# Order of ScalarE's evictions and exps, and the slots of one weight conversion, in a two-layer cross-attention kernel

## The chip, the cores and the metric

The kernel runs on one core of a Trainium2 chip. The metric is the device time of one execution in microseconds, here the median of three runs. Matrix products run on TensorE (PE in the profile), elementwise work on ScalarE (ACT), VectorE (DVE) and GpSimd (POOL); SyncE (SP) issues nearly all transfers.

## The reference, cut to what matters

Two transformer layers on `x` of 4 x 512 x 512 (batch, rows, features), 16 heads of 32. The first layer has masked self attention, cross attention to `ctx` and an MLP; the second has cross attention with a key mask and an MLP. Each attention block is, with the layer norm of its input ahead of it:

```python
q = ln_out @ w_q + b_q
k, v = split(encoder_states @ w_kv + b_kv)
scores = einsum('bhqd,bhkd->bhqk', q, k) / sqrt(HD)
scores = scores * mask - 10000.0 * (1.0 - mask)
probs = softmax(scores)
ctx = merge_heads(einsum('bhqk,bhkd->bhqd', probs, v))
x = x + ctx @ w_co + b_co
```

All is float32. The linear products are made as three products of a high and a low part (`hi*hi + hi*lo + lo*hi`), so each weight and each activation is first split: ScalarE writes the high part `w_hi` (line 1219), GpSimd or VectorE the rest `w_lo` (lines 587, 977).

## The kernel before, in words

The work is cut into 28 **units**: one block (self, cross, two MLP halves, keys, two MLP halves) of one batch entry. Units 0 to 3 are self attention, 4 to 7 cross attention, 16 to 19 the second layer's attention ("keys"); the rest are MLP halves. Attention units 0 to 7 form one chain, 16 to 19 another; units 0 and 16 open a chain, 7 and 19 end it.

An attention unit has 16 **slots** `s`. In each, a **quad** of four heads of one 128-row query tile goes through the pipeline. TensorE's order in a slot, written out in its `attention_slot`, is: the scores of this quad (line 856); the products with `v` of the quad two slots back (line 871); then four times a transpose of one probability tile of the quad one slot back (line 833) with a quarter of the slot's **linear job** (lines 730 to 732) behind it; then, in some slots, the transposes of the reciprocals (line 841) and of input tiles of the next unit (line 825). `jobs_in` names the linear job of each slot: slots 0 to 3 and 8 to 9 the rest of this unit's `q` and `k`, slots 4 to 7 the output product of the unit before (`o`), slots 10 to 15 `v`, `k` and `q` of the next unit. Slots 10 to 15 of units 7 and 19 have none.

Every slot's job goes into the same PSUM bank (a second one only where a slot has two jobs). So the first matmul of a slot's job waits in `bank_clear` until the job of the slot before has been evicted. ScalarE evicts `q`, `k` and `v` (`evict`, lines 1174 and 1179), VectorE the `o` jobs. 136 slots of the kernel open with an eviction of ScalarE.

ScalarE's order in a slot is written out too. The exps of the last two tiles of a quad are deferred into the next slot, so a slot begins with them (line 1193), then come the eviction of the job of the slot before, `context_high` (line 1211) and `weight_high` (line 1219) where there are any, two copies of transposed tiles (line 1187), a third exp, a copy, the fourth exp, a copy, and at the end the reciprocals (line 1203) and the staging of input tiles (lines 1158, 1162). `exponent` waits for a row minimum of VectorE, `copy_item` for a transpose, `evict` for the last matmul of its job (`a_done`). In slot 13 one input tile stands amid the slot (`amid`): TensorE's transpose of it waits for GpSimd's normalisation (line 597), and ScalarE stages it ahead of the third exp.

`highs_in` says in which slots weights are converted: ScalarE makes `w_hi`, GpSimd `w_lo` at the end of its own slot, and SP issues the load one slot earlier, at the end of its slot, behind that slot's other transfers. The first cross unit (`u == B`, unit 4) converts the cross output weights (phase 1, slot 3) piece by piece in slots 8 to 11. They are first used by the `o` jobs of slots 4 to 7 of unit 5. Unit 3 converts other weights, two pieces a slot, in its slots 9 to 12.

VectorE's slot is: mask the scores (line 997, not for keys), then four row minima (line 1019, or 1013 for keys) with low parts of tiles, of the context and statistics between them. GpSimd's slot is: high parts of tiles, a normalisation, the spread of the reciprocals, the bias of the residual (line 619, slots 12 to 15), in cross units the additive mask (line 625, slots 14, 15, 0 and 1), and last `w_lo` (line 587).

Of the kernel before, what the change touches and what calls it, by code (L numbers as in the profile page):

```python
# [5 lines left out]
B, S, D = 4, 512, 512  # L6
HEADS, HD = 16, 32
HID = 4 * D
KT = D // P
TT = S // P  # L10
G = P // HD
# [5 lines left out]
QUADS = NG * TT  # L17
# [8 lines left out]
OPENS, ENDS = (0, 4 * B), (2 * B - 1, 5 * B - 1)  # L26
# [9 lines left out]
def attends(u):  # L36
    return KINDS[u // B] != "mlp"
# [64 lines left out]
def highs_in(u, s):  # L102

    phase = u // B
    if u in OPENS or u == B:
        at = 8 if u == B else 2
        return [(phase, 3, s - at)] if at <= s < at + KT else []
    if u == B - 1 or u in ENDS:
        n = phase + 1
        if 2 <= s < 2 + KT:  # L110
            return [(n, 2, s - 2)]
        if 9 <= s < 13:
            slot, kt = (1, 2 * (s - 9)) if s < 11 else (0, 2 * (s - 11))
            return [(n, slot, kt), (n, slot, kt + 1)]
    return []
# [109 lines left out]
def xattn_program(nc, ins, out):  # L225
# [54 lines left out]
    with ctx:  # L280
# [137 lines left out]
        def wait_low(engine, piece):  # L418
            where, n = low_no[piece]
            engine.wait_ge(w_lo_done[where], n + 1)  # L420

        def fetch(engine, piece):
            phase, slot, kt = piece
            n = piece_no[piece]
            if n >= RAW:
                wait_low(engine, pieces[n - RAW])
            engine.dma_start(w_raw[:, n % RAW, :], weights[phase][slot](kt)).then_inc(w_loaded[n % RAW], 16)
# [5 lines left out]
        def _(sp):  # L433
            def load_tile(key):
                what, u, t = key
                n = x_no[key]
                if n >= XIN:
                    sp.wait_ge(x_lo, n - XIN + 1)
                if what == "e":
                    src = ctx_in  # L440
                else:
                    src = source[u // B]
                    if source_phase[u // B] is not None:
                        sp.wait_ge(stored[t], 16 * (B * source_phase[u // B] + u % B + 1))
                sp.dma_start(xin[:, n % XIN, :], dram_rows(src, u, t)).then_inc(x_loaded[n % XIN], 16)

            def load_res(u, t):
                if u:
                    sp.wait_ge(stored[t], 16 * u)
                if added_phase[u // B] is not None:  # L450
                    sp.wait_ge(stored[t], 16 * (B * added_phase[u // B] + u % B + 1))
                sp.dma_start(res[:, t, :], dram_rows(added[u // B], u, t)).then_inc(res_loaded[t], 16)

            def store(what, u, t):
                sp.wait_ge(d_free, d_no[what, u, t] + 1)
                sp.dma_start(dram_rows(result[u // B], u, t), res[:, t, :]).then_inc(stored[t], 16)

            def load_out_bias(phase):
                n = sum(B * TT for p in out_bias if p < phase)
                if n:  # L460
                    sp.wait_ge(res_biased, n)
                sp.dma_start(obias[:, :], ins[out_bias[phase]].rearrange("(a n) -> a n", a=1).broadcast_to([P, D]))\
                    .then_inc(bias_loaded, 16)

            def load_mask(u, qt):
                if u:
                    sp.wait_ge(s_free, QUADS * u - TT + qt + 1)
                    sp.wait_ge(mask_done, TT if u == B else plan.mask_no[u - 1, qt] + 1)
                sp.dma_start(mask[:, qt, :], dram_rows(mask_batch if u else mask_shared, u, qt)).then_inc(mask_loaded[qt], 16)
# [7 lines left out]
            def attention_slot(u, s):  # L477
                n = u + 1
                kind = KINDS[n // B]
                if u == B and s == 0:  # L480
                    load_out_bias(1)
                if kind == "self" and 1 <= s < 5:
                    load_tile(("l", n, s - 1))
                if attends(n) and kind != "self":
                    if 2 <= s < 4:
                        load_tile(("e", n, 2 * s - 4))
                        load_tile(("e", n, 2 * s - 3))
                    if 4 <= s < 6:
                        load_tile(("l", n, s - 4))
                    if 9 <= s < 11:  # L490
                        load_tile(("l", n, s - 7))
                if kind == "mlp":
                    if 4 <= s < 8:
                        load_tile(("l", n, s - 4))
                    if 12 <= s < 14:
                        load_tile(("l", n + 1, 2 * s - 24))
                        load_tile(("l", n + 1, 2 * s - 23))
                if u not in OPENS and OUT_AT < s <= OUT_AT + TT:
                    store("o", u - 1, s - OUT_AT - 1)
                if s == 10:  # L500
                    for t in range(TT):
                        load_res(u, t)
                if KINDS[u // B] == "cross" and s == 0:
                    load_mask(u, TT - 1)
                if kind == "cross" and 13 <= s:
                    load_mask(n, s - 13)
                if kind == "keys" and s == 9:
                    load_keys(n)
                if s + 1 < QUADS:
                    for piece in highs_in(u, s + 1):  # L510
                        fetch(sp, piece)
                if u in ENDS and s == QUADS - 1:
                    for piece in slot_pieces(n // B, 3):
                        fetch(sp, piece)
# [638 lines left out]
        def _(act):  # L1153
# [12 lines left out]
            def evict(key):  # L1166
                what, u, i = key
                act.wait_ge(a_done, a_no[key] + 1)
                body = body_of(u)
                src = bank(plan.bank_of[key])  # L1170
                if what == "v":
                    if body >= 2:
                        act.wait_ge(av_done, ITEMS * (body - 1))
                    nc.scalar.activation(v_sb[:, body % 2, i, :], src, ACT.Copy).then_inc(a_free, 1)  # L1174
                    return
                if u not in OPENS:
                    act.wait_ge(s_done, G * (QUADS * (body - 1) + TT * (i + 1)))
                name, c = biases[u // B][0 if what == "q" else 1]
                nc.scalar.activation((q32 if what == "q" else k32)[:, i, :], src, ACT.Identity, bias=vec(name, c + i))\  # L1179
                    .then_inc(a_free, 1)  # L1180
# [9 lines left out]
            def exponent(n):  # L1190
                c = n % ITEMS
                act.wait_ge(rowmin_done, n + 1)
                nc.scalar.activation(probs[:, n % PROBS, :], probs[:, n % PROBS, :], ACT.Exp, bias=rowmin[:, c:c + 1],  # L1193
                                     scale=-1.0, accum_out=rowsum[:, c:c + 1]).then_inc(exp_done, 1)
# [42 lines left out]
            def attention_slot(u, s):  # L1237
                quad = QUADS * body_of(u) + s
                opening = u in OPENS and s == 0
                base = NG * body_of(u)  # L1240
                amid, ends = tiles_in(u, s)
                if not opening:
                    exponent(G * quad - 2)
                    exponent(G * quad - 1)
                    for key in jobs_in(u, s - 1) if s else jobs_in(u - 1, QUADS - 1):
                        if key[0] != "o":
                            evict(key)
                if s == CTX_AT:
                    context_high(base)
                if s % TT == 2 and s != 6 and not (u in OPENS and s == 2):  # L1250
                    context_high(base + s // TT - 1)
                for piece in highs_in(u, s):
                    weight_high(piece)
                if not opening:
                    copy_item(G * (quad - 1))
                    copy_item(G * (quad - 1) + 1)
                if amid:
                    stage(amid)
                exponent(G * quad)
                if not opening:  # L1260
                    copy_item(G * (quad - 1) + 2)
                exponent(G * quad + 1)
                if not opening:
                    copy_item(G * (quad - 1) + 3)
                if s % TT == 0 and not opening:
                    copy_reciprocals(base + s // TT - 1)
                for tile in ends:
                    stage(tile)
# [126 lines left out]
```

## Time and profile before

| | |
|---|---|
| median of three runs | 2275.56 us (2274.27 to 2280.97) |
| profiled execution | 2281.1 us |
| its span, first to last instruction | 2279.3 us |
| PE, ACT, DVE, POOL busy | 94%, 65%, 57%, 34% |
| mean granted clock of TensorE | 0.992 of full speed |

The profiled execution is 0.24% above the median. A row of the trace's timeline has the start in us, the duration in us, the engine, the line, the operation, what it writes and reads, the shapes and a count; a bracket at its end is the idle time of the engine just before it and what ended that idle time.

### The profile page before, as it was taken

How to read it: one execution, taken by the hardware profiler on the slowest of the kernel's cores; microseconds unless marked ns; L12 is line 12 of the kernel's file. 1: busy time of each engine (PE TensorE's matmuls, PEld its weight loads, DVE VectorE, ACT ScalarE, POOL GpSimd, SP SyncE). 2: the span in 40 equal slices, each digit the busy share in tenths (PEclk: the TensorE clock that was granted, in tenths of full speed). 3: DMA queues.
4: the chain of work that ended last, by engine and by line, in shares of the span. 5: the costliest groups of instructions: out<-in, count | busy, mean ns of one | idle time of the engine just before them, and what ended most of it. 6: DMA issues, size and time to landing. Idle time of an engine off the chain costs nothing.

```text
span 2279.3 us, 44136 instructions
## 1 busy us (share of the span) xinstructions
PE 2143.1 (94%) x16897; PEld 1610.9 (71%) x16897; DVE 1308.3 (57%) x2449; ACT 1487.5 (65%) x3396; POOL 764.7 (34%) x713
## 2 busy tenths in 40 slices
PE   5899999989899999989999999999999979999999
PEld 3677676757676676657787877667676757887787
DVE  4878787887888888963333234454545453334331
ACT  4888888888788888872333235888888894234421
POOL 3412222161422314254555234140404154347320
PEclk9999999999999999989999999999999999999999
DMA  4001011021211111213124133010101031133211
GB/s 162 11 1 57 1 52 34 29 70 47 63 46 48 43 48 48 93 34 102 56 79 130 62 104 113 7 52 20 58 19 59 25 102 61 65 99 102 73 51 51
DMA packets 73720, 135.55 MB, mean 59 GB/s; under 512 B 8253, under 2 KB 8873, under 8 KB 73513
## 3 DMA queue, kind: packets, MB, share of 16 engines
q1 hardware_dynamic: 71784, 129.59, 17.4%
q10 hardware_dynamic: 1728, 3.15, 0.4%
q8 instruction: 137, 2.24, 0.4%
q14 instruction: 71, 0.57, 0.1%
HBM read 103.34 MB, written 29.36 MB: 58 GB/s over the span
## 4 chain that ended last, share of the span: by engine, by line
PE 73%; ACT 9%; POOL 7%; DVE 6%; issue 4%; DMA 0%; ACTq 0%; SPq 0%; POOLq 0%; DVEq 0%
PE psum L730 16%; PE psum L731 15%; PE psum L732 15%; PE psum L833 12%; PE psum L856 7%; PE psum L871 5%; POOL xin L597 4%; ACT probs L1193 3%; ACT xin L1162 2%; PE psum L825 2%; DVE probs L997 2%; POOL rstd L595 1%; DVE probs L1019 1%; ACT pT L1187 1%; PE psum L841 1%
## 5 line engine op out<-in xcount | busy, mean ns | idle before, releaser
L1187 ACT ACTIVATE pT<-psum 128x512 f32<-128x512 f32 x768 | 454.0, 594 | 184.5 <-PE psum L833 181.6
L1193 ACT ACTIVATE probs<-probs,rowmin 128x512 f32<-128x512 f32 x768 | 549.9, 720 | 32.5 <-DVE rowmin L1019 30.1
L833 PE MATMUL psum<-ident,probs 128*128 128x128 f32 x3072 | 470.7, 278 | 17.9 <-ACT pT L1187 13.7
L833 PEld LDWEIGHTS psum<-ident,probs 128*128 128x128 f32 x3072 | 365.3, 142 | 136.2 <-issue 62.4
L997 DVE SCALAR_TENSOR_TENSOR probs<-psum,mask 128x2048 f32<-128x2048 f32 x128 | 293.2, 2291 | 160.4 <-PE psum L856 160.2
L1019 DVE CUSTOM_DVE_ANT_0 probs<-probs,maskadd 128x512 f32<-128x512 f32 x512 | 377.5, 780 | 3.3
L1228 ACT ACTIVATE probs<-psum,vecs 128x512 f32<-128x512 f32 x128 | 88.2, 689 | 422.3 <-PE psum L732 422.3
L871 PEld LDWEIGHTS psum<-pT,v_sb 128*32 128x32 f32 x6144 | 160.2, 111 | 156.3 <-issue 93.1
L1046 DVE TENSOR_TENSOR hT_lo<-probs,hT_hi 128x512 fp32r<-128x512 f32 x128 | 99.5, 786 | 282.0 <-ACT hT_hi L1235 282.0
L597 POOL TENSOR_SCALAR xin<-xin,moments,rstd 128x512 f32<-128x512 f32 x108 | 247.8, 2294 | 11.8
L611 POOL COPY rspread<-rinv 128x512 f32<-128x512 f32 x48 | 39.9, 832 | 624.4 <-DVE rinv L1028 624.4
L1013 DVE CUSTOM_DVE_ANT_0 probs<-psum,maskadd 128x512 f32<-128x512 f32 x256 | 163.6, 684 | 125.4 <-PE psum L856 125.4
L856 PE MATMUL psum<-k,q 32*128 32x512 f32 x1536 | 223.4, 652 | 8.2 <-ACT k L1179 5.9
L987 DVE TENSOR_TENSOR res<-psum,res 128x512 f32<-128x512 f32 x112 | 76.9, 688 | 264.6 <-PE psum L732 264.2
L871 PE MATMUL psum<-pT,v_sb 128*32 128x128 f32 x6144 | 213.1, 280 | 8.3 <-ACT pT L1187 6.9
L730 PE MATMUL psum<-encT_hi,w_hi 128*128 128x512 f32 x448 | 194.4, 434 | 14.5 <-ACT v_sb L1174 6.2
L730 PE MATMUL psum<-w_hi,hT_hi 128*128 128x512 f32 x512 | 199.6, 390 | 0.0
L732 PE MATMUL psum<-w_hi,hT_lo 128*128 128x512 f32 x512 | 199.2, 389 | 0.0
L731 PE MATMUL psum<-w_lo,hT_hi 128*128 128x512 f32 x512 | 199.2, 389 | 0.0
L730 PE MATMUL psum<-yT_hi,w_hi 128*128 128x512 f32 x448 | 195.6, 437 | 3.1 <-ACT k L1179 2.4
L1162 ACT ACTIVATE xin<-psum,vecs 128x128 f32<-128x128 f32 x448 | 167.8, 459 | 21.1 <-PE psum L825 19.9
L587 POOL TENSOR_TENSOR w_lo<-w_raw,w_hi 128x512 fp32r<-128x512 f32 x84 | 116.5, 1403 | 181.2 <-ACT w_hi L1219 181.2
(78 smaller groups left out, 3718.7 us busy)
## 6 DMA issues: line engine op xcount, KB each, us to landing
resid<-res SPq DMA_DIRECT2D x96, 256.0 KB, 2.0
xin<-resid SPq DMA_DIRECT2D x96, 256.0 KB, 3.5
res<-resid SPq DMA_DIRECT2D x96, 256.0 KB, 4.1
xin<-in_ctx SPq DMA_DIRECT2D x32, 256.0 KB, 4.6
w_raw<-in_L_xattn_w SPq DMA_DIRECT2D x32, 256.0 KB, 3.7
xin<-in_x SPq DMA_DIRECT2D x16, 256.0 KB, 4.6
res<-in_x SPq DMA_DIRECT2D x16, 256.0 KB, 4.3
mask<-in_mask_Bx1xSxS_ff SPq DMA_DIRECT2D x16, 256.0 KB, 2.6
```

The costliest lines, as they stand in the source:

```text
L597: nc.gpsimd.tensor_scalar(xin[:, i, :], xin[:, i, :], moments[:, i, 0:1], rstd[:, i, 1:2], ALU.subtract, ALU.mult).then_inc(ln_norm, 1)
L730: mm(dst, lhs[0], rhs[0], start=first, stop=False)
L731: mm(dst, lhs[0], rhs[1], start=False, stop=False)
L732: return mm(dst, lhs[1], rhs[0], start=False, stop=last)
L833: end = nc.tensor.transpose(dst[:, kt * P:(kt + 1) * P], probs[:, n % PROBS, kt * P:(kt + 1) * P], ident[:, :])
L856: mm(bank(SCORE + g), q32[h, j, qt * P:(qt + 1) * P], k32[h, j, :], start=True, stop=True)\
L871: end = mm(psum[HD * g:HD * (g + 1), AV, qt * P:(qt + 1) * P], v_sb[:, body % 2, kt, c:c + HD], pT[:, g, kt, :], start=kt == 0, stop=kt == ...
L997: nc.vector.scalar_tensor_tensor(out=probs[:, half:half + G, :], in0=psum[:, SCORE:SCORE + G, :], scalar=-SCALE, in1=mask[:, s % TT, :].un ...
L1019: nc.vector.tensor_tensor_reduce(out=probs[:, n % PROBS, :], in0=probs[:, n % PROBS, :], in1=maskadd[:, s % TT, :], scale=1.0, scalar=3.0e ...
L1162: end = nc.scalar.activation(staged(key)[:, ft, :], src[:, ft, :], ACT.Identity, bias=vec(shift, ft), scale=vec(scale, ft))
L1187: nc.scalar.activation(pT[:, n % G, :, :].rearrange("p k q -> p (k q)"), psum[:, TRANS + e % 2, :], ACT.Copy)\
L1193: nc.scalar.activation(probs[:, n % PROBS, :], probs[:, n % PROBS, :], ACT.Exp, bias=rowmin[:, c:c + 1], scale=-1.0, accum_out=rowsum[:, c ...
```

## The change

Three edits. ScalarE's slot now evicts the linear job first and makes the two deferred exps after it. The four pieces of the cross output weights are converted in slots 14 and 15 of unit 4 and 0 and 1 of unit 5. SP, which fetches a piece one slot ahead, looks across the end of a unit for it.

```diff
 def highs_in(u, s):
     phase = u // B
-    if u in OPENS or u == B:
-        at = 8 if u == B else 2
-        return [(phase, 3, s - at)] if at <= s < at + KT else []
+    if u in OPENS:
+        return [(phase, 3, s - 2)] if 2 <= s < 2 + KT else []
+    if u == B:
+        return [(phase, 3, s - 14)] if s >= 14 else []
+    if u == B + 1:
+        return [(phase, 3, s + 2)] if s < 2 else []
...
-                if s + 1 < QUADS:
-                    for piece in highs_in(u, s + 1):
-                        fetch(sp, piece)
+                for piece in highs_in(u, s + 1) if s + 1 < QUADS else [] if u in ENDS else highs_in(u + 1, 0):
+                    fetch(sp, piece)
...
                 if not opening:
-                    exponent(G * quad - 2)
-                    exponent(G * quad - 1)
                     for key in jobs_in(u, s - 1) if s else jobs_in(u - 1, QUADS - 1):
                         if key[0] != "o":
                             evict(key)
+                    exponent(G * quad - 2)
+                    exponent(G * quad - 1)
```

## Rows read from the trace of the kernel before

**Rows 1.** The page's part 1: busy us, share of the span, instructions.

```profile
PE 2143.1 (94%) x16897; PEld 1610.9 (71%) x16897; DVE 1308.3 (57%) x2449; ACT 1487.5 (65%) x3396; POOL 764.7 (34%) x713
```

**Rows 2.** Waits of PE: line, releaser, us in total, times, longest.

```profile
PE psum L730 <- ACT v_sb L1174: 17.4, 20, 1.6
...
PE psum L856 <- ACT k L1179: 5.9, 4, 2.3
PE psum L730 <- ACT k L1179: 4.3, 10, 1.0
...
PE psum L730 <- ACT q L1179: 3.3, 5, 0.9
...
PE psum L871 <- ACT v_sb L1174: 1.2, 2, 0.6
```

**Rows 3.** Timeline, a slot without input tiles (unit 2, slots 3 to 4).

```profile
303.73 0.40 PE L732 MATMUL psum<-encT_hi,w_lo 128*128 128x512 f32 x1
...
304.05 0.72 ACT L1193 ACTIVATE probs<-probs,rowmin 128x512 f32<-128x512 f32 x1
...
305.46 0.68 ACT L1179 ACTIVATE k<-psum,vecs 128x512 f32<-128x512 f32 x1
...
306.83 0.60 ACT L1187 ACTIVATE pT<-psum 128x512 f32<-128x512 f32 x1 [0.69 <-PE psum L833]
```

**Rows 4.** Timeline, a slot behind a staged tile (unit 6, slot 12).

```profile
854.65 1.51 ACT L1162 ACTIVATE xin<-psum,vecs 128x128 f32<-128x128 f32 x4 [0.43 <-PE psum L825]
856.04 0.73 ACT L1193 ACTIVATE probs<-probs,rowmin 128x512 f32<-128x512 f32 x1
...
857.45 0.60 ACT L1174 ACTIVATE v_sb<-psum 128x512 f32<-128x512 f32 x1
...
858.10 0.50 PE L730 MATMUL psum<-w_hi,encT_hi 128*128 128x512 f32 x1 [0.81 <-ACT v_sb L1174]
...
859.54 0.60 ACT L1187 ACTIVATE pT<-psum 128x512 f32<-128x512 f32 x1 [1.01 <-PE psum L833]
```

**Rows 5.** Timeline, the tile amid slot 13 (unit 16).

```profile
1512.99 2.09 POOL L597 TENSOR_SCALAR xin<-xin,moments,rstd 128x512 f32<-128x512 f32 x1
...
1515.14 0.66 PE L825 MATMUL psum<-ident,xin 128*128 128x128 f32 x4
```

**Rows 6.** Timeline, a slot with context_high (unit 1, slot 10).

```profile
237.30 0.50 PE L730 MATMUL psum<-w_hi,encT_hi 128*128 128x512 f32 x1 [0.91 <-ACT q L1179]
...
238.73 0.60 ACT L1187 ACTIVATE pT<-psum 128x512 f32<-128x512 f32 x1 [0.38 <-PE psum L833]
```

**Rows 7.** Timeline, the opening unit 0, slots 3 to 4.

```profile
70.61 0.58 ACT L1187 ACTIVATE pT<-psum 128x512 f32<-128x512 f32 x1
...
73.22 1.14 PE L856 MATMUL psum<-k,q 32*128 32x512 f32 x8 [2.25 <-ACT k L1179]
```

**Rows 8.** Timeline of PE, scores opening slots 8 and 14: unit 4, then 5.

```profile
576.00 0.71 PE L856 MATMUL psum<-k,q 32*128 32x512 f32 x4
...
631.02 0.71 PE L856 MATMUL psum<-k,q 32*128 32x512 f32 x4
...
700.63 1.14 PE L856 MATMUL psum<-k,q 32*128 32x512 f32 x8
...
751.68 1.14 PE L856 MATMUL psum<-k,q 32*128 32x512 f32 x8
```

**Rows 9.** Timeline of DVE, then of POOL, unit 4 slot 14.

```profile
634.63 0.69 DVE L1019 CUSTOM_DVE_ANT_0 probs<-probs,maskadd 128x512 f32<-128x512 f32 x1
...
635.91 1.78 DVE L1019 CUSTOM_DVE_ANT_0 probs<-probs,maskadd 128x512 f32<-128x512 f32 x1
...
635.35 1.80 POOL L619 TENSOR_TENSOR res<-res,obias 128x512 f32<-128x512 f32 x1
```

**Rows 10.** The page's part 5: the low parts of weights on POOL.

```profile
L587 POOL TENSOR_TENSOR w_lo<-w_raw,w_hi 128x512 fp32r<-128x512 f32 x84 | 116.5, 1403 | 181.2 <-ACT w_hi L1219 181.2
```

**Rows 11.** Timeline of ACT, unit 4, slots 14 and 15.

```profile
637.74 0.72 ACT L1193 ACTIVATE probs<-probs,rowmin 128x512 f32<-128x512 f32 x1 [0.50 <-DVE rowmin L1019]
...
642.50 0.60 ACT L1187 ACTIVATE pT<-psum 128x512 f32<-128x512 f32 x1 [0.82 <-PE psum L833]
```

**Rows 12.** Timeline of ACT, unit 3, slot 12.

```profile
490.60 1.16 ACT L1219 ACTIVATE w_hi<-w_raw 128x512 fp32r<-128x512 f32 x2
491.63 1.17 ACT L1187 ACTIVATE pT<-psum 128x512 f32<-128x512 f32 x2
```

## The prediction, made before the changed kernel ran

> **What bounds the kernel now.** I read the page's shares first: PE is busy 94% of the span, no other engine over 65% [rows 1]. So the change can win only where PE stands idle, and loses wherever it makes PE stand longer. The second view is the list of PE's waits. Its largest entries that this change can touch are waits for an eviction of ScalarE [rows 2]: 17.4 + 5.9 + 4.3 + 3.3 + 1.2 = 32.1 us. That is the ceiling of the reorder: 1.4% of the time. The third view is the timeline, slot by slot, to see how much of each wait is only the order of ScalarE's queue.
>
> In a plain slot it costs nothing [rows 3]. The last matmul of the job ends at 303.73 + 0.40 = 304.13; ScalarE starts the deferred exps at 304.05, the eviction at 305.46, and then still stands 0.69 us until PE has transposed the next tile. PE doesn't wait. Behind a staged tile it is otherwise [rows 4]: the staging makes ScalarE late, the exps start at 856.04, the eviction at 857.45, and PE waits 0.81 us for it, while the matmuls to be evicted were done before the staging. After that ScalarE itself stands 1.01 us waiting for PE. The two engines wait for each other in turn; that is what the reorder can undo.
>
> **The change part by part.** I call the units by their numbers in the code and count the waits of [rows 2] on the timeline.
>
> *1. Slots 11 and 12 of units 5, 6, 16, 17, 18.* Ten waits for `v_sb` of 0.81 to 0.86, of the pattern of [rows 4]. With the eviction at 856.04 it ends at 856.64; PE is ready at 858.10 - 0.81 = 857.29, so the wait is gone. The exps then end where the eviction ended before, so the first copy is not late, and the second takes its 0.81 out of ScalarE's 1.01 of idle time. Gain 10 x 0.83 = 8.3. Unit 4 has this pattern too once its conversions are gone (part 6): 2 x 0.82 = 1.6.
>
> *2. Slot 13 of units 3 to 6 and 16 to 18.* Seven waits of about 0.87, but here PE's next work is the tile amid the slot, whose normalisation on GpSimd ends at 1512.99 + 2.09 = 1515.08, and PE transposes it at 1515.14 [rows 5]. A PE that comes 0.86 earlier waits there for GpSimd. What is late next is line 597, and it is tied to the staging one slot before, not to the eviction. I keep 0.04 to 0.1 of each: 0.4 in all. In slot 14 of the same units seven small waits of 0.22 (part of the 4.3) go: 1.5.
>
> *3. Slots 9 and 10 of units 0 to 2.* Six waits of 0.90 to 0.95 (four `k` and `q` of the pattern of [rows 6] in units 1 and 2, two in unit 0), 5.5 in all. Slot 9 gives its 0.90. In slot 10 `context_high` also stands ahead of the copies and ScalarE idles only 0.38, so the third transpose then waits for the first copy: 0.4 of the second 0.91. Per unit 1.3, three units: 3.9.
>
> *4. Unit 3, slot 12.* One wait of 1.6, the longest of the 17.4. ScalarE runs two conversions and two copies back to back there [rows 12]; PE comes earlier but the copies don't. 0.2.
>
> *5. The opening units 0 and 16.* The scores of slot 4 need `k`, evicted in that slot: 2.25 and 2.07 of the 5.9. ScalarE's last copy ends at 70.61 + 0.58 = 71.19; an eviction of 0.68 right there ends at 71.9, not 73.2 [rows 7]: 1.3 each. The products with `v` in slot 2 lose their 0.6 each [rows 2]. Together 2.6 + 1.2 = 3.8. The remaining two entries of the 5.9 (0.78 each) are evictions ahead of slot 0, which nothing moves. Three more small waits of 0.2 to 0.3 in early slots go: 0.7.
>
> Sum of the reorder: 8.3 + 1.6 + 0.4 + 1.5 + 3.9 + 0.2 + 3.8 + 0.7 = 20.4.
>
> What the reorder **adds** is a wait. ScalarE's queue now stands at the eviction until the job's last matmul is done, with two exps and the copies queued behind it; PE waits for the copies and VectorE's reciprocals for the exps. The trace has no such wait, so I bound it. Where ScalarE is late it is 0. In a plain slot it is 304.13 - 304.05 = 0.08 [rows 3], and it costs nothing up to the 0.69 that ScalarE idles a moment later. Above that it would cost the excess. I take 0. The exps come one eviction later, 0.6 to 0.7; their tiles are transposed third and fourth in the slot, behind two quarters of a job, so PE finds them ready.
>
> *6. The moved conversions.* Slots 8 to 13 of unit 4 last 631.02 - 576.00 = 55.02, the same slots of unit 5, which does the same without conversions, 751.68 - 700.63 = 51.05 [rows 8]. Moving them away gives back 3.97, ScalarE's `w_hi` and GpSimd's `w_lo` both. In their new place nothing is removed, so they cost again what isn't covered. ScalarE: half a us per piece, beside an idle time of 0.82 in slot 15 [rows 11]; covered. SP: each of the four loads now stands behind a mask load that waits for a slot already past, and is issued a slot ahead as before; covered by that slot. GpSimd: `w_lo` of 1.4 [rows 10] comes behind the mask and bias work of these slots, and its own user is four slots away; the mask of the next unit is needed a slot and more later. What it does to VectorE is the open cost. A row minimum of 0.69 took 1.78 while GpSimd ran line 619 [rows 9], and ScalarE waited 0.50 for row minima in slot 14 [rows 11]. So each `w_lo` can stretch VectorE by 1.1. Lower end: 0, covered by ScalarE's 0.82 and the reserves of slots 0 and 1. Upper end: all four whole, 4 x 1.4 = 5.6. I take 0.5, near the lower end, since slot 15 with its 0.82 stands behind the only tight one. Net of part 6: 3.5.
>
> "Who interferes with whom" in the page "SBUF — State Buffer" of the Trainium skill says of the port pair that VectorE and GpSimd share that it is an exclusive lock, held for a whole instruction, behind which the other engine stands still. By that rule each `w_lo` would block VectorE for its whole length, and the sum would be 18.8, that of rival B below. The trace agrees with a lock: the 1.78 [rows 9] ends 0.54 after GpSimd's instruction does.
>
> **Sum.** 20.4 + 3.5 = 23.9. The profiled execution of 2281.1 would be 2257.2. The median stands 0.24% lower; the same 23.9 off 2275.6 gives **2251.7**, 1.05% less.
>
> **Rivals.**
>
> *A, the forecast*: 2248 to 2256, as slots 11 and 12 give all or three quarters. Chance 0.56. A better case, 2243 to 2247, if the earlier PE also pulls GpSimd's normalisation forward in slot 13 (up to 7 x 0.8): 0.08.
>
> *B, the conversions only move*: VectorE pays all of 4 x 1.4 = 5.6 in the new slots instead of 0.5, PE waits for the copies behind the late exps: 2256.8. For it: [rows 9], and the 0.50 in slot 14 says VectorE is tight there. Against it: three of the four slots have ScalarE idle. 0.15.
>
> *C, the waits come back as waits for copies*: ScalarE or VectorE is the real bound in slots 9 to 12, and half of parts 1 and 3 (13.8) is lost to copies and row minima: 2251.7 + 6.9 = 2258.6. For it: the 0.38 of [rows 6]. Against it: the 1.01 of [rows 4]. 0.12.
>
> *D, slower*: the new wait at the head of ScalarE's slot. Some 100 of the 136 evictions stand in plain slots. If `a_done` came later than the modelled end of the matmul by more than the 0.69 of idle time, each slot would lose the excess; it decides from 23.9 / 100 = 0.24 of excess, a wait of 0.93. At 1.2, another quarter of a job, it costs 100 x 0.5 = 50: 2302. Against it: the 0.08 of [rows 3]. 0.04.
>
> *E, it doesn't do what it says*: the matmul's wait is put down to the eviction, but weights or tiles come as late, and only part 6 stays: 2272. Against it: the weights were ready a unit before, the tiles a slot before. 0.05.
>
> **How the numbers follow.** The likeliest is A, 2251.7. From 2245 to 2262 lie A, B, C and half of the better case; D, E and the rest, about 0.13, lie outside. A measurement of this kernel can tell 0.3%, 6.8 us, from no change. Faster by more: A with the better case, B and C, 0.91. Within: E, 0.05. Slower: D, 0.04.
>
> **What would show it.** PE's waits for `v_sb`, `k` and `q` of line 1174 and 1179 should fall from 32 to under 5 us; PE's waits for line 597 grow by about 5; the waits for `pT` stay about as they are or grow by 2; slots 8 to 13 of unit 4 last as long as those of unit 5. Plain slots keep their length, and ScalarE shows a gap of 0.1 or less ahead of evictions. Gaps of over 0.7 ahead of evictions would mean D; `v_sb` waits that stay, E; longer slots 14 to 1 around unit 5's start, B.

## The result, and the profile after

The changed kernel takes 2246.7 us (median of four runs, 2244.65 to 2248.66) against 2278.26 for the kernel before, beside which it was run. The ratio is 0.986, with an interval of 0.9847 to 0.9874: 31.6 us faster. Forecast were 23.9 us and a ratio of 0.9895. The profiled execution after is 2244.65, with a span of 2242.9.

Part 1 of the page after, to read beside [rows 1]:

```profile
PE 2124.6 (95%) x16897; PEld 1606.8 (72%) x16897; DVE 1308.6 (58%) x2449; ACT 1489.4 (66%) x3396; POOL 765.0 (34%) x713
```

The same 16897 matmuls and the same work everywhere; but PE's busy time fell by 18.5 us. The work didn't shrink, so most of what is gone had been waiting that was shown as busy (1.6 of it is the clock in unit 16, see the last fences of this section). That is the first hint at what the forecast missed.

Of PE's waits before, those that [rows 2] leaves out and that are needed here:

```profile
PE psum L825 <- POOL xin L597: 24.6, 24, 1.4
...
PE psum L825 <- ACT pT L1187: 15.4, 14, 2.5
PE psum L833 <- ACT pT L1187: 13.7, 15, 2.2
...
PE psum L871 <- ACT pT L1187: 6.9, 6, 2.1
```

PE's waits after, to read beside [rows 2]:

```profile
PE psum L827 <- POOL xin L599: 32.5, 30, 2.3
PE psum L835 <- ACT pT L1189: 16.4, 21, 2.3
PE psum L827 <- ACT pT L1189: 15.3, 19, 2.2
...
PE psum L873 <- ACT pT L1189: 8.0, 8, 2.1
...
PE psum L858 <- ACT k L1181: 3.5, 4, 1.0
```

The waits for `v_sb` and `q` are gone, those for `k` fell from 10.2 to 3.5, of which 1.7 are the two ahead of slot 0, which nothing moved. The wait for GpSimd's normalisation, 24 times and 24.6 us in all before, is now 30 times and 32.5. The waits for `pT` in these lines grew from 36.0 to 39.7, by 3.7; the prediction allowed 2. ScalarE's wait ahead of an eviction, the sign of rival D, shows in no slot outside the opening units and the first jobs of unit 16.

Unit 6, slot 12 after, all engines, to read beside [rows 4]:

```profile
835.47 0.61 ACT L1176 ACTIVATE v_sb<-psum 128x512 f32<-128x512 f32 x1
...
835.78 0.65 PE L835 MATMUL psum<-ident,probs 128*128 128x128 f32 x4
835.95 0.75 ACT L1195 ACTIVATE probs<-probs,rowmin 128x512 f32<-128x512 f32 x1
836.19 0.48 PE L732 MATMUL psum<-w_hi,encT_hi 128*128 128x512 f32 x1
```

And two more rows of the same place before, of PE and of its weight loads (PEld):

```profile
856.63 0.66 PE L833 MATMUL psum<-ident,probs 128*128 128x128 f32 x4
```

```profile
858.10 0.19 PEld L730 LDWEIGHTS psum<-w_hi,encT_hi 128*128 128x128 f32 x1 [1.05 <-ACT v_sb L1174]
```

The eviction now stands ahead of the exps and is done before PE has transposed. From the transposes to the first matmul of the job it is 836.19 - 835.78 = 0.41 after; before it was 858.10 - 856.63 = 1.47. PE lost 1.06 there, and the weight loads show it (1.05). PE's own row showed 0.81, because the modelled end of the transposes (0.66) reaches 0.25 into the wait. The slot as a whole got shorter by 0.62 only (8.72 to 8.10): at its end PE now waits for a copy.

```profile
841.24 0.63 PE L827 MATMUL psum<-ident,xin 128*128 128x128 f32 x4 [0.23 <-ACT pT L1189]
```

What a slot lasts is read from the scores that open it. Unit 16, slots 11 and 12, first before, then after:

```profile
1492.35 0.71 PE L856 MATMUL psum<-k,q 32*128 32x512 f32 x4
...
1500.68 0.71 PE L856 MATMUL psum<-k,q 32*128 32x512 f32 x4
```

```profile
1464.43 0.71 PE L858 MATMUL psum<-k,q 32*128 32x512 f32 x4
...
1471.62 0.71 PE L858 MATMUL psum<-k,q 32*128 32x512 f32 x4
```

Slot 11 went from 8.33 to 7.19: 1.14, for a wait shown with 0.86. Slot 13 of the same unit, after, POOL and then PE, to read beside [rows 5]:

```profile
1482.86 2.09 POOL L599 TENSOR_SCALAR xin<-xin,moments,rstd 128x512 f32<-128x512 f32 x1
...
1485.01 0.44 PE L827 MATMUL psum<-ident,xin 128*128 128x128 f32 x2 [1.17 <-POOL xin L599]
```

There the wait changed its releaser, as forecast, and the slot kept its length (9.35 before and after). Slots 8 to 13 of unit 4, to read beside [rows 8]:

```profile
565.11 0.71 PE L858 MATMUL psum<-k,q 32*128 32x512 f32 x4
...
614.36 0.71 PE L858 MATMUL psum<-k,q 32*128 32x512 f32 x4
```

49.25 instead of 55.02. In slot 4 of the opening unit 16 the granted clock differs: the view by stretches, where PEclk stands ahead of the last two figures, of ten us from just ahead of the slot's first scores, before (0.83) and after (1.00):

```profile
1442.00:1452.00 10.00, 9.44 (x80) 7.02 (x80) 2.75 (x9) 5.14 (x12) 1.88 (x2) 0.83 0.01 2
```

```profile
1417.00:1427.00 10.00, 9.87 (x117) 7.07 (x118) 3.65 (x12) 8.14 (x21) 1.87 (x2) 1.00 0.01 2
```

### The profile page after: what moved, and what is told of

Its sections match the earlier page's. It is cut to its first block, busy times and chain, and to the rows that moved or that the text cites. A ratio compares the mean times of both kernels' runs of the same rounds, so it can differ in the third digit from the quotient of the medians.

```text
span 2242.9 us, 44136 instructions
## 1 busy us (share of the span) xinstructions
PE 2124.6 (95%) x16897; PEld 1606.8 (72%) x16897; DVE 1308.6 (58%) x2449; ACT 1489.4 (66%) x3396; POOL 765.0 (34%) x713
## 4 chain that ended last, share of the span: by engine, by line
PE 74%; POOL 8%; DVE 8%; ACT 5%; issue 4%; DMA 0%; SPq 0%; ACTq 0%; POOLq 0%; DVEq 0%
PE psum L732 15%; PE psum L733 15%; PE psum L734 15%; PE psum L835 12%; PE psum L858 8%; PE psum L873 6%; POOL xin L599 5%; DVE probs L999 3%; PE psum L827 2%; DVE probs L1021 2%; ACT xin L1164 2%; POOL rstd L597 2%; ACT pT L1189 1%; ACT probs L1195 1%; DVE encT_lo L973 1%
## 5 line engine op out<-in xcount | busy, mean ns | idle before, releaser
L1021 DVE CUSTOM_DVE_ANT_0 probs<-probs,maskadd 128x512 f32<-128x512 f32 x512 | 382.4, 789 | 3.3
```

The costliest lines, as they stand in the source:

```text
L1021: nc.vector.tensor_tensor_reduce(out=probs[:, n % PROBS, :], in0=probs[:, n % PROBS, :], in1=maskadd[:, s % TT, :], scale=1.0, scalar=3.0e ...
```

## The experiments

Two theories stood against each other for the 7.7 us beyond the forecast. **T**: the list of waits is too short by about 0.25 us per wait, and holds no wait below that. **R**: the list is the whole, and the excess comes from the moved conversions.

### e1_reorder_alone: one part alone

```diff
-    if u in OPENS:
-        return [(phase, 3, s - 2)] if 2 <= s < 2 + KT else []
-    if u == B:
-        return [(phase, 3, s - 14)] if s >= 14 else []
-    if u == B + 1:
-        return [(phase, 3, s + 2)] if s < 2 else []
+    if u in OPENS or u == B:
+        at = 8 if u == B else 2
+        return [(phase, 3, s - at)] if at <= s < at + KT else []
```

> The reorder without the moved conversions (they stay in slots 8 to 11 of unit 4). Theory T: every wait of PE for an eviction was about 0.25 us longer than the idle time shown for PE, because the modelled ends of the transposes ahead of it cover that much, and waits under 0.25 were not shown at all; so the reorder alone gives about 28 us of the 31.6 (2250 us). Rival R, the list of PE's waits is the whole of it: 20.4 us (2258), and the excess over the forecast comes from the moved conversions.

Measured: 2249.67 against 2278.9, ratio 0.9869 (0.9849 to 0.9889): 29.2 us. T holds: R's 20.4 lies outside the interval (25.3 to 34.4). The reorder brings nearly all. The scores that open slots 8 and 14 of unit 4 in its trace:

```profile
565.07 0.71 PE L855 MATMUL psum<-k,q 32*128 32x512 f32 x4
...
618.41 0.71 PE L855 MATMUL psum<-k,q 32*128 32x512 f32 x4
```

These slots last 53.34; the changed kernel needs 4.1 less there.

### e2_move_alone: the other part alone

```diff
+                    exponent(G * quad - 2)
+                    exponent(G * quad - 1)
                     for key in jobs_in(u, s - 1) if s else jobs_in(u - 1, QUADS - 1):
                         if key[0] != "o":
                             evict(key)
-                    exponent(G * quad - 2)
-                    exponent(G * quad - 1)
```

> The moved conversions without the reorder. T: 3 to 4 us (2274.5), slots 8 to 13 of unit 4 lasting 51 us as in unit 5. R: about 11 us (2267). In the opening unit 16 the granted clock after the long wait of slot 4 should read below 1 again, as in the kernel before, since the wait of 2.07 is there.

Measured: 2278.56 against 2278.9, ratio 0.9997 (0.9988 to 1.0007): no difference. R's 11 us is refuted, but T's 3 to 4 is missed as well, for the interval ends at 2.7. Unit 4 in its trace, the scores of slots 8, 14 and 15 and of slot 0 of unit 5:

```profile
578.92 0.71 PE L858 MATMUL psum<-k,q 32*128 32x512 f32 x4
...
629.95 0.71 PE L858 MATMUL psum<-k,q 32*128 32x512 f32 x4
...
637.25 0.71 PE L858 MATMUL psum<-k,q 32*128 32x512 f32 x4
...
645.12 0.71 PE L858 MATMUL psum<-k,q 32*128 32x512 f32 x4
```

Slots 8 to 13 last 51.03, as long as unit 5's: 3.99 given back, as forecast. But slot 15 lasts 7.87; before it was 645.36 - 638.31 = 7.05:

```profile
638.31 1.14 PE L856 MATMUL psum<-k,q 32*128 32x512 f32 x8
...
645.36 1.14 PE L856 MATMUL psum<-k,q 32*128 32x512 f32 x8
```

Slot 15 of e2 on VectorE, GpSimd and ScalarE, one row each:

```profile
641.59 1.62 DVE L1021 CUSTOM_DVE_ANT_0 probs<-probs,maskadd 128x512 f32<-128x512 f32 x1
...
641.37 1.28 POOL L589 TENSOR_TENSOR w_lo<-w_raw,w_hi 128x512 fp32r<-128x512 f32 x1 [1.27 <-ACT w_hi L1221]
...
643.25 0.72 ACT L1195 ACTIVATE probs<-probs,rowmin 128x512 f32<-128x512 f32 x1 [0.40 <-DVE rowmin L1021]
```

The row minimum takes 1.62 instead of 0.69 beside the moved `w_lo`, ends 0.56 after it, and ScalarE waits for it. That is rival B's mechanism at a fifth of its price: 0.8 in slot 15 and, by the scores of its slots, 0.3 in unit 5; not 5.6. The exclusive lock of "Who interferes with whom" ("SBUF — State Buffer", the Trainium skill) again agrees with how the row minimum ends. Rival B's price, the whole length of each piece, isn't seen.

In the changed kernel slot 15 lasts 628.24 - 621.47 = 6.77, though ScalarE waits longer there for such a row minimum:

```profile
627.10 0.73 ACT L1195 ACTIVATE probs<-probs,rowmin 128x512 f32<-128x512 f32 x1 [1.00 <-DVE rowmin L1021]
```

So with the reorder the move costs less, as this wait doesn't lengthen the slot; no run shows what covers it. The net gain of about 2.9 in the slots of e2 isn't seen in the medians. In the profiled execution other slots were longer by as much (last section); what hides it in the other executions stays open.

### e3_unlisted_slots: only where the list shows nothing

```diff
+                    listed = {9, 10, 13} if u < B - 1 else {3, 12, 13, 14} if u == B - 1 else \
+                        {12, 13, 14} if u == B else {3} if u == 2 * B - 1 else set() if u == 5 * B - 1 else \
+                        {11, 12, 13, 14}
+                    first = not (s in listed or u in OPENS and s < 5)
+                    if not first:
+                        exponent(G * quad - 2)
+                        exponent(G * quad - 1)
                     for key in jobs_in(u, s - 1) if s else jobs_in(u - 1, QUADS - 1):
                         if key[0] != "o":
                             evict(key)
-                    exponent(G * quad - 2)
-                    exponent(G * quad - 1)
+                    if first:
+                        exponent(G * quad - 2)
+                        exponent(G * quad - 1)
```

The conversions stand as in the kernel before.

> The conversions as before; ScalarE evicts first only in those slots in which the list of waits of the kernel before shows PE idle for no eviction (none over 0.1 us), and keeps the old order in all slots that the list shows. R: no gain, 0 us. T: about 6 us faster: 0.27 in slot 1 of ten units, 0.31 in slots 9 and 10 of the keys units and of unit 7, some 0.3 in slot 5 of the opening units.

Measured: 2272.97 against 2278.9, ratio 0.9979 (0.997 to 0.9988): 5.9 us (2.7 to 6.8), where R said none. Unit 5, slot 1, the transposes and the first matmul of the job, before and then in this run:

```profile
654.65 0.65 PE L833 MATMUL psum<-ident,probs 128*128 128x128 f32 x4
655.30 0.50 PE L730 MATMUL psum<-encT_hi,w_hi 128*128 128x512 f32 x1
```

```profile
654.30 0.65 PE L832 MATMUL psum<-ident,probs 128*128 128x128 f32 x4
654.71 0.48 PE L729 MATMUL psum<-encT_hi,w_hi 128*128 128x512 f32 x1
```

0.65 from start to start before, with no bracket; 0.41 now. A wait of 0.24 hid whole under the 0.65 of the transposes. The slot got shorter by 0.27 in all ten units that don't open a chain, 2.7 in all. Slots 9 and 10 of units 16 to 18 gave 0.31 each, 1.9 in all, and slot 15 of units 3 to 6 gave 0.29 each.

### e4_one_exp_ahead: half of the shift

```diff
+                    exponent(G * quad - 2)
                     for key in jobs_in(u, s - 1) if s else jobs_in(u - 1, QUADS - 1):
                         if key[0] != "o":
                             evict(key)
-                    exponent(G * quad - 2)
                     exponent(G * quad - 1)
```

> As the changed kernel, but with one of the two deferred exps ahead of the eviction and one behind it: the eviction comes 0.71 us earlier than before, not 1.41. T: a wait of 1.06 in slots 11 and 12 keeps 0.35, of which PE's row shows 0.1; some 16 such slots and the openings give back about 8 us: 2255. R: a wait of 0.83 keeps 0.12, so about 3 us are given back: 2249.7.

Measured: 2250.97 against 2278.9, ratio 0.9876 (0.9862 to 0.989), so 27.9 us faster, 3.7 less than the changed kernel's 31.6. By the total it is R's: of what is given back the interval allows 0.2 to 6.5, so R's 3 and not T's 8. For the single slot the rows say otherwise. Unit 16, slot 11, and the list of waits of this run:

```profile
1470.67 0.66 PE L835 MATMUL psum<-ident,probs 128*128 128x128 f32 x4
1471.49 0.50 PE L732 MATMUL psum<-w_hi,encT_hi 128*128 128x512 f32 x1 [0.16 <-ACT v_sb L1176]
```

```profile
PE psum L732 <- ACT v_sb L1176: 2.2, 10, 0.7
```

From start to start it is 0.82, 0.41 more than without a wait; the bracket shows 0.16. So a slot keeps about 0.4, as T said (0.35; R had 0.12). T's count was wrong: not 16 such slots but nine, slot 11 of units 4 to 6 and 16 to 18 and slot 12 of 16 to 18, which are 0.38 to 0.43 longer than in the changed kernel. Slot 12 of units 4 to 6 gave nothing back, for there PE waits for a copy as it is.

### e5_normalise_first: the wait that took the place

```diff
+                if amid:
+                    normalise_tile(amid)
                 for tile in tiles_in(u, s - 1)[1] if s else []:
                     tile_high(tile)
-                for tile in [amid] + ends:
-                    if tile and tile[0] == "l":
+                for tile in ends:
+                    if tile[0] == "l":
                         normalise_tile(tile)
```

> As the changed kernel, but in slot 13 GpSimd normalises the tile that stands amid the slot before it makes the high part of the tile before, for which it has to wait for ScalarE's staging. Theory P: after the reorder PE waits in seven slots 13 for that normalisation (line 599 there); it needs only statistics that are two slots old, so it can run in GpSimd's idle time ahead of the staging; about 1.1 us in each of seven slots, 7 us faster than the changed kernel (2240), and the waits of PE for the normalisation fall from 30 to 23. Rival Q: the copies or the low parts in slot 13 are as late, and under 2 us are won (2245).

Measured: 2238.47 against 2280.0, ratio 0.9823 (0.9807 to 0.9839): 8.2 us less than the changed kernel's 2246.7, the fastest of all. The two weren't run side by side; each beside its own runs of the kernel before, the difference is 10.0. P holds. Unit 16, slot 13: GpSimd's normalisation, PE's transpose of that tile, and the wait in the list of this run:

```profile
1477.55 2.09 POOL L599 TENSOR_SCALAR xin<-xin,moments,rstd 128x512 f32<-128x512 f32 x1
...
1481.37 0.60 PE L829 MATMUL psum<-ident,xin 128*128 128x128 f32 x4
```

```profile
PE psum L829 <- POOL xin L599: 22.0, 22, 1.1
```

The normalisation ends at 1479.64, 1.7 ahead of the transpose, and PE no longer stands. The number of these waits fell from 30 to 22. The seven slots 13 got shorter by 1.0 to 1.4 each, 8.6 in all; slot 15 of units 4 to 6 got longer by 0.4 to 0.5, and slots 14 and 15 of unit 3 by 1.9 together. The two profiled executions differ by 5.8.

### e6_longer_head: a longer head

```diff
                             evict(key)
+                    if 1 <= s < 5 and u not in OPENS:
+                        nc.scalar.activation(spare[:, :].rearrange("p (k q) -> p k q", q=P), ident[:, :].unsqueeze(1).broadcast_to([P, TT, P]), ACT.Copy)
                     exponent(G * quad - 2)
```

The tile `spare` is new, and nothing reads it.

> As the changed kernel, with one more ScalarE copy of 512 columns (some 0.55 us) behind the eviction in slots 1 to 4 of the ten units that don't open a chain, so 40 times: the exps and copies behind the eviction come that much later, as if the eviction had waited. Theory: ScalarE's idle time of 0.5 to 0.8 in plain slots takes it, at most 0.1 each, under 4 us (2247 to 2251). Rival: each delay reaches PE through the copies, 40 x 0.5 = 20 us (2267).

Measured: 2246.29 against 2280.0, ratio 0.9857 (0.9838 to 0.9875): the same as the changed kernel. Unit 6, slot 2, ScalarE, and the scores that open slots 2 and 3:

```profile
762.47 0.62 ACT L1250 ACTIVATE spare<-ident 128x512 f32<-128x512 f32 x1
...
765.02 1.27 ACT L1190 ACTIVATE pT<-psum 128x512 f32<-128x512 f32 x2
```

```profile
761.78 0.71 PE L859 MATMUL psum<-k,q 32*128 32x512 f32 x4
...
768.55 0.71 PE L859 MATMUL psum<-k,q 32*128 32x512 f32 x4
```

In the changed kernel the two copies had 0.54 of idle time between them:

```profile
764.43 0.60 ACT L1189 ACTIVATE pT<-psum 128x512 f32<-128x512 f32 x1 [0.54 <-PE psum L835]
```

Here they follow each other, and the slot keeps its 6.77. In seven of the ten units slots 1 to 4 all keep their length. So plain slots bear 0.5 us more at their head, and D's price isn't there. In units 3, 7 and 19, which also convert a weight there, slot 2 got longer by 0.1, and slot 3 of units 3 and 7 by 0.26.

### e7_normalise_first_before: the same edit without the change

The edit of e5 on the kernel before.

> The kernel before, with GpSimd's normalisation of the tile amid slot 13 ahead of the high part of the tile before, and nothing else. Theory: in the kernel before PE comes to that tile just as the normalisation ends (0.04 us of waiting), because the eviction holds PE back in the same slot; so the edit that gives 8 us on top of the changed kernel gives little here, 0 to 2 us (2278). Rival: the normalisation cost PE as much before the change, and the edit gives 6 to 8 us here too (2271).

Measured: 2279.01 against 2280.58, ratio 0.9996 (0.9985 to 1.0007): nothing. In its trace slot 13 of units 16 to 18 got shorter by 0.26 each, too little to see in the medians. The wait for the normalisation was nearly all made by the reorder, and only then is there much to win.

## Why the prediction was right, and where its sizes were not

The direction and the main mechanism held, and 2246.7 lies in the range of 2245 to 2262; the sum was 7.7 short of the 31.6. The time lies below A's own 2248 to 2256, where the better case was expected (2243 to 2247), but not for that case's reason: GpSimd's normalisation didn't come forward, and slot 13 kept its length. That it fell there is luck. Point by point, measured slot by slot from the scores that open each, in the two profiled executions:

- **Parts 1 and 3, under-sized.** The step that failed is taking the bracket on PE's row as the price of a wait ("ten waits ... of 0.81 to 0.86"). From start to start they are 1.05 to 1.14. Part 1: the ten slots gave 10.1 instead of 8.3. Eight gave 1.08 to 1.14; slot 12 of units 5 and 6 gave only 0.62, as there a copy is late after all, against what [rows 4] was read to show. Unit 4's two gave 1.7 for 1.6. Part 3: slots 9 and 10 of units 0 to 2 gave 4.8 instead of 3.9; that slot 10 gives only part of its wait was right (0.4).
- **Slot 14, under-sized** for the same reason: 0.49 each, not 0.22; 3.1 in all instead of 1.5 (in unit 4 the moved conversions leave 0.18 of it; in e1 it is 0.49 there too). Slot 13 of units 0 to 2, of which the list has only unit 1's, with 0.16, gave 0.42 each.
- **Slot 13 of the seven units, right**: 0.3 for 0.4, and PE's waits for line 599 grew by 7.9 where about 5 were named. e5 and e7 show the chain.
- **The ceiling of 32.1, wrong as a ceiling.** The reorder alone stayed below it (29.2), but it holds listed waits only. The shortest that the list counts is 0.16; with the hidden 0.25, waits of up to 0.4 have no entry. e3 measures what these are worth: 5.9 us. The largest part is slot 1 of ten units, 0.27 each.
- **Part 4**: 0.9 instead of 0.2, in three slots that moved both ways; not followed further.
- **Part 5, right**: slots 2 and 3 of the openings gave 3.9 for 3.8 (the wait ahead of slot 4's scores falls at the end of slot 3). But slot 4 of unit 16 fell by another 1.59, from 8.79 to 7.20, with the clock. The sum has no term for it. It is likely a gain of the change all the same: in unit 16 the clock fell in all four traces with the long wait and in none of the five with a shorter one (last section).
- **Part 6, right in sum**: the changed kernel against e1, slots 8 to 13 of unit 4 gave 4.1 and slots 14 to 0 took 0.4 (0.3 in slot 14, 0.3 in slot 0 of unit 5, less 0.2 gained in slot 15), so 3.7 net for 3.5. The medians differ by 2.4 to 3.0, too little to tell. That the cost of the new place was near the lower end was in part luck: alone, the move costs 1.1 there (e2), twice the 0.5 taken, and only behind the reorder 0.4.
- **The new wait at the head** costs nothing in plain slots: the 0 was right, and e6 widens it to half a us.

The profiled executions differ by 36.4, the medians by 31.6; the one before was 2.8 above its median and the one after 2.1 below. So the gains by slot add up to more than the medians hold; what differs between the executions of one kernel stays open.

"Identifying the Most-Contended Engine" in the page "Perfetto Trace Analysis" of the Trainium skill says that the busy share of matmuls is no good measure of how near TensorE is to its peak. This trace agrees: 18.5 us of PE's busy time went without a matmul less, and most of it had been waiting.

## What to carry to other kernels

Read a wait of TensorE from start to start against a like place without one, or from the row of its weight loads, not from the bracket on the matmul: here each was 0.25 longer, and those below that showed nothing. In a queue written by hand, work that frees a buffer of the bound engine goes ahead of work that nobody needs yet, if its input is ready when the queue gets there. When the wait is gone, look who releases the next one in the same slot, and move that: here it gave 8 us more, and nothing without the first step.

## What the runs showed of the hardware that was not expected

The granted clock fell after a wait of PE of about two us, in some executions and not in others. The scores of slot 4 in the opening units come after a wait of 2.25 in unit 0 and 2.07 in unit 16. Before, the clock stayed at 1.00 in unit 0 and was 0.83 in unit 16, a stretch partly at the lower of the two levels. Before, unit 0:

```profile
73.00:83.00 10.00, 9.78 (x116) 6.90 (x116) 8.44 (x13) 6.74 (x16) 2.67 (x2) 1.00 0.01 2
```

In e2, whose order there is that of the kernel before, both fell:

```profile
75.00:85.00 10.00, 10.00 (x104) 6.58 (x104) 7.60 (x13) 5.21 (x13) 2.67 (x2) 0.86 0.01 2
```

```profile
1444.00:1454.00 10.00, 10.00 (x102) 7.39 (x95) 3.40 (x12) 6.60 (x16) 0.00 (x0) 0.87 0.01 2
```

Such a slot lasts about 1.5 longer (8.72 instead of 7.20 in unit 0 of e2). In the profiled execution of e2 this slot and slot 0 of unit 0, which took 1.35 longer for a reason not followed, hide the 2.9. After the change the same waits are 1.0 and 0.8, and the clock stayed at 1.00 in both units.

The other traces tell more. Four kernels have the long waits there: the kernel before, e2, e3 and e7. In unit 16 the clock fell in all four traces, in unit 0 in those of e2 and e3 only. In the five others (the changed kernel, e1, e4, e5 and e6) the waits are 0.8 to 1.6, the longest in e4, and the clock stayed at 1.00 in both units of each. One execution of each kernel was traced, so how often it falls isn't known.
